# Transformer block with sixteen experts: residual and expert rows summed in the output tensor, expert 1's second weight loaded in the attention

**Profiler page.** How to read it: one execution, slowest core, us unless ns; L and a number is a source line. 1 busy time by engine, 2 the same in 40 slices (tenths; PEclk the granted TensorE clock), 3 DMA queues, 4 the chain that set the end, 5 groups by cost and what they waited for, 6 DMA issues and landing times.

```text
span 694.6 us, 11480 instructions
## 1 busy us (share of the span) xinstructions
PE 659.0 (95%) x4115; PEld 513.7 (74%) x4115; DVE 434.1 (62%) x1050; ACT 284.1 (41%) x686; POOL 102.7 (15%) x107
## 2 busy tenths in 40 slices
PE   6978999999999999999889878999999999999997
PEld 2826677675857766889768776888888888888885
DVE  0047766556565646867675664876767676777763
ACT  0134413222121327532643333555555555555550
POOL 0022020101102000000201550311111111111110
PEclk9899999999999999999999799999999999999999
DMA  8959947244260600121500896988888888888734
GB/s 291 425 201 367 288 201 258 75 182 149 108 239 18 257 1 1 60 102 34 231 1 1 280 312 172 375 297 289 293 287 291 283 285 287 287 284 285 258 90 172
DMA packets 34088, 144.38 MB, mean 208 GB/s; under 512 B 9748, under 2 KB 11668, under 8 KB 27276
## 3 DMA queue, kind: packets, MB, share of 16 engines
q1 hardware_dynamic: 28860, 132.97, 52.4%
q0 software_dynamic: 5200, 11.03, 7.2%
HBM read 123.16 MB, written 21.05 MB: 208 GB/s over the span
## 4 chain that ended last, share of the span: by engine, by line
PE 61%; issue 27%; DVE 7%; POOL 3%; ACT 1%; DMA 1%; POOLq 0%; DVEq 0%; SPq 0%
PE bank L805 21%; PE bank L824 5%; PE bank L814 4%; PE bank L826 4%; PE bank L825 4%; PE bank L424 3%; PE bank L774 2%; PE bank L433 2%; PE bank L760 1%; PE bank L611 1%; POOL x_all L1129 1%; PE bank L612 1%; PE bank L613 1%; POOL rstd L1111 1%; PE bank L535 1%
## 5 line engine op out<-in xcount | busy, mean ns | idle before, releaser
L805 PE MATMUL bank<-scratch,stream 128*128 128x160 f32 x1024 | 145.0, 303 | 3.9 <-DVE scratch L1613 2.3
L805 PEld LDWEIGHTS bank<-scratch,stream 128*128 128x128 f32 x1024 | 142.7, 192 | 6.6 <-DVE scratch L1613 2.6
L1643 DVE TENSOR_TENSOR w2lo<-stream,w2hi 128x512 fp32r<-128x512 f32 x128 | 87.7, 685 | 38.6 <-ACT w2hi L1067 38.5
L1067 ACT ACTIVATE w2hi<-stream 128x512 fp32r<-128x512 f32 x128 | 77.1, 615 | 0.0
L824 PE MATMUL bank<-w2hi,h1hi 128*128 128x512 f32 x128 | 52.1, 407 | 0.4 <-ACT scratch L1073 0.4
L1178 POOL DMA_INDIRECT acc<-late,tokens x15 | 20.3, 1354 | 205.8 <-DVE late L1631 205.8
L1645 DVE TENSOR_TENSOR h1lo<-scratch,h1hi 128x128 fp32r<-128x128 f32 x128 | 37.4, 292 | 21.0 <-ACT h1hi L1075 21.0
L826 PE MATMUL bank<-w2hi,h1lo 128*128 128x512 f32 x128 | 50.1, 391 | 0.0
L825 PE MATMUL bank<-w2lo,h1hi 128*128 128x512 f32 x128 | 49.7, 388 | 0.0
L879 ACT ACTIVATE stage<-bank 128x512 f32<-128x512 f32 x18 | 10.8, 598 | 86.7 <-PE bank L424 84.4
L1111 POOL TENSOR_TENSOR rstd<-ve,mhalf 128x1 f32<-128x1 f32 x24 | 13.2, 549 | 217.2 <-DVE ve L1201 217.2
(11 more groups left out here) (243 smaller groups left out, 1214.8 us busy)
## 6 DMA issues: line engine op xcount, KB each, us to landing
stream<-w SPq DMA_DIRECT2D x32, 2048.0 KB, 8.3
stream<-ctx_tr SPq DMA_DIRECT2D x8, 2048.0 KB, 7.6
stream<-ctx_nat SPq DMA_DIRECT2D x8, 2048.0 KB, 7.7
dispatched<-stageB SPq DMA_DIRECT2D x1, 5120.0 KB, 28.8
late<-dispatched SPq DMA_DIRECT2D x15, 256.0 KB
stream<-wqkv SPq DMA_DIRECT2D x1, 3072.0 KB, 22.9
stage<-phi SPq DMA_DIRECT2D x8, 256.0 KB, 7.4
acc<-x_all SPq DMA_DIRECT2D x1, 2048.0 KB, 7.4
```

Of the source, the lines that this page charges most:

```text
L805: last = nc.tensor.matmul(bank[2 + f % 2][:, 0:CAP], W1[q][:, k, f * P:(f + 1) * P], bufT[q][:, k, :], start=(k == 0), stop=(k == DK - 1))
L1067: nc.scalar.activation(w2hi[:, f, :], W2[q][:, f, :], ACT.Copy).then_inc(s["m_w2hi"], 1)
L1643: v.tensor_tensor(w2lo[:, f, :], W2[q][:, f, :], w2hi[:, f, :].bitcast(F32), ALU.subtract).then_inc(s["m_w2lo"], 1)
```

**Timings so far.**

| what | value |
|---|---|
| median of 3 runs (lowest to highest) | 695.98 us (693.3 to 697.17) |
| profiled execution: its own time, its span | 696.79 us, 694.6 us |
| TensorE matmul, busy share of the span | 659.0 us, 95% |
| VectorE, ScalarE, GpSimd busy | 434.1, 284.1, 102.7 us |
| chain that ended last | PE 61%, issue 27%, DVE 7%, POOL 3% |
| granted TensorE clock at 408 to 417.4 us, 428 to 438.6 us | 1.00, 0.84 |
| DMA engines' busy share at 390 to 400, 400 to 410, 410 to 415 us | 1.02, 1.09, 1.04 |
| TensorE busy at 683.1 to 690 us, 690 to 694.6 us | 6.90, 0.91 us |

**Reference program.**

```python
hidden_after_attn = hidden_states + proj_out
ln2 = _layernorm(hidden_after_attn, ln2_weight, ln2_bias).reshape(-1, H_)
probs = jax.nn.softmax(ln2 @ router_weight.T, axis=-1)
top_p, top_i = jax.lax.top_k(probs, TOP_K)            # E = 16 experts, TOP_K = 2
cap = int(np.ceil(T * TOP_K / E * CAP_FACTOR))        # 160 rows for each expert
...
keep = pos < cap
buf = buf.at[exp_idx, pos_c].add(ln2[tok] * keep[:, None].astype(dtype))
h1 = jax.nn.gelu(jnp.einsum('ech,efh->ecf', buf, moe_w1))   # 512 -> 1024
h2 = jnp.einsum('ecf,ehf->ech', h1, moe_w2)                 # 1024 -> 512
out_ent = h2[exp_idx, pos_c] * (gate * keep.astype(dtype))[:, None]
moe_out = jnp.zeros((T, H_), dtype).at[tok].add(out_ent)
return hidden_after_attn + moe_out.reshape(S_, B_, H_)
...
x = x + _L0_ffn_ref(...)
```

**Patch.** The residual is written to the output tensor itself instead of `acc`; the attention's output is added there in two halves of four tiles each, the first of them issued between GpSimd's normalisation steps; all 16 experts' rows are added there by indirect transfers, and places without a row carry an index out of bounds and are skipped. `combine`, the tables for it, the reading back, the last additions and the last stores go, and the last expert's second layer takes the remainder first as the others do. The load of `W2[1]` is issued at the end of the attention's value step rather than with `W1[1]`. Expert 0's first matmuls wait for one input piece each, and the transposes of expert 1's rows stand ahead of the last three pieces of expert 0's second layer.

```diff
@@ sync
-            sp.dma_start(acc[0:ROWS, :].rearrange("(r p) d -> p r d", p=P), x_all[:, :, :]).then_inc(s["acc_in"], 16)
+            sp.dma_start(out_dram, x_all[:, :, :]).then_inc(s["acc_in"], 16)
             sp.wait_ge(s["c_last"], 3)
             sp.dma_start(W1[0], ...).then_inc(s["w1_in0"], 16)
             sp.dma_start(W2[0], ...).then_inc(s["w2_in0"], 16)
+            sp.wait_ge(s["d_v"], CH)
+            sp.dma_start(W2[1], ...).then_inc(s["w2_in1"], 16)
             sp.wait_ge(s["e_p"], NT)
             sp.dma_start(W1[1], ...).then_inc(s["w1_in1"], 16)
-            sp.dma_start(W2[1], ...).then_inc(s["w2_in1"], 16)
-            sp.wait_ge(s["acc_sum"], 16)
+            sp.wait_ge(s["acc_sum0"], 16)
             sp.wait_ge(s["scattered"], 16 * NT * TOPK)
...
+            sp.wait_ge(s["acc_in"], 16)
             sp.wait_ge(s["rows_out0"], 32 * (E // 2))
-            sp.wait_ge(s["rows_out1"], 32 * (E // 2 - 1))
-            for r in range(NT):
-                sp.dma_start(x_all[:, r, :], acc[r * P:r * P + P, :]).then_inc(s[f"acc_back{r // 4}"], 16)
-            for r in range(NT):
-                sp.wait_ge(s["g_out"], r + 1)
-                sp.dma_start(out_dram[:, r, :], x_all[:, r, :]).then_inc(s["stored"], 16)
-            sp.wait_ge(s["stored"], 16 * NT)
+            sp.wait_ge(s["rows_out1"], 32 * (E // 2))
@@ tensor
-            layer1(0, 0), layer2(0, 0), buf_t(0, 1), layer1(0, 1), buf_t(1, 0), layer2(0, 1)
+            layer1(0, 0, first=True)
+            pe.wait_ge(s["m_act"], FK)
+            pe.wait_ge(s["w2_in0"], 16)
+            remainder(0, 0), main_rows(0, 0, range(5)), buf_t(0, 1), main_rows(0, 0, range(5, FK))
+            layer1(0, 1), buf_t(1, 0), layer2(0, 1)
...
-            layer1(i, 0), buf_t(i, 1), layer2(i, 0), layer1(i, 1), layer2(i, 1, last=True)
-            combine(0, 0), combine(0, 1), combine(0, 2)
-            for r in range(NT):
-                combine(1, r)
-                r + 3 < NT and combine(0, r + 3)
+            layer1(i, 0), buf_t(i, 1), layer2(i, 0), layer1(i, 1), layer2(i, 1)
@@ tensor, layer1
-                    for k in range(DK):
+                    order = (2, 3, 0, 1) if first and f == 0 else range(DK)
+                    for k in order:
+                        if first and f == 0 and k != order[-1]:
+                            pe.wait_ge(s["r_hot"], NT + order.index(k) + 1)
+                        elif first and f == 0:
+                            pe.wait_ge(s["m_bufe"], 1)
@@ gpsimd
-            for r in range(NT):
+            def add_attention(h):
+                at = slice(HT * h, HT * h + HT)
+                pool.wait_ge(s["e_h"], HT * h + HT)
+                pool.wait_ge(s["acc_in"], 16)
+                pool.dma_start(out_dram[:, at, :], z3_all[:, at, :], accum_op=ALU.add).then_inc(s[f"acc_sum{h}"], 16)
+            for r in range(HT + 1):
                 rsqrt("e", r)
-            pool.wait_ge(s["acc_in"], 16)
-            pool.dma_start(acc[0:ROWS, :]..., z3_all, accum_op=ALU.add).then_inc(s["acc_sum"], 16)
-            pool.wait_ge(s["zeroed"], 64)
+            add_attention(0)
+            for r in range(HT + 1, NT):
+                rsqrt("e", r)
+            add_attention(1)
+            pool.wait_ge(s["zeroed"], 32)
...
-            for e in range(E - 1):
+            for e in range(E):
...
-                    out=acc, out_offset=bass.IndirectOffsetOnAxis(ap=tokens[0][:, e:e + 1], axis=0),
-                    in_=rows_out[q][:, 0, :], in_offset=None, compute_op=ALU.add,
+                    out=out_rows, out_offset=bass.IndirectOffsetOnAxis(ap=tokens[0][:, e:e + 1], axis=0),
+                    in_=rows_out[q][:, 0, :], in_offset=None, bounds_check=ROWS - 1, oob_is_err=False, compute_op=ALU.add,
@@ vector
-                for k in range(DK):
+                for k in (2, 3, 0, 1):
                     last = v.tensor_scalar(bufT[0][:, k, :], bank[k][:, 0:CAP], ...)
-                last.then_inc(s["m_bufe"], 1)
+                    last.then_inc(s["m_bufe" if k == 1 else "r_hot"], 1)
...
-            inputs_first(), last_table()
+            inputs_first()
...
-            hot_tables()
...
-            for r in range(NT):
-                dve.wait_ge(s[f"acc_back{r // 4}"], 64)
-                dve.wait_ge(s["c_sum"], r + 1)
-                v.tensor_tensor(x_all[:, r, :], bank[LAST_BANK[r]][:, :], x_all[:, r, :], ALU.add).then_inc(s["g_out"], 1)
```

More of the change, by code:

```diff
@@ L56 @@
 C_TOK = C_IOTA + CAP
-C_DUMP, C_LAST = C_TOK + NT, C_TOK + NT + 2
-C_END = C_LAST + 2
+C_END = C_TOK + NT
 KW = P + HG
@@ L84, in build @@
         dispatched = nc.dram_tensor("dispatched", [SLOTS, DW], F32).ap()
-        acc = nc.dram_tensor("acc", [ROWS + CAP, D], F32).ap()
-        last_dram = nc.dram_tensor("last_dram", [1, ROWS], F32).ap()
         stream = sb("stream", [P, 16384])
@@ L134, in build @@
         WprojLo = over("WprojLo", "late", 4096, [REP, D])
-        hot_last = [over(f"hot_last{i}", "late", 4096 + i * ROWS, [ROWS]) for i in range(2)]
-        last_slots = wloop[:, 4096:4096 + ROWS]
         bufT = [scratch[:, 640 * q:640 * q + 640].rearrange("p (k c) -> p k c", k=DK) for q in range(2)]
@@ L159, in build @@
         z5 = z5w[:, :, 0:D]
-        last_hi = [over(f"last_hi{i}", "qbuf", 2 * i * D, [D]) for i in range(2)]
-        last_lo = [over(f"last_lo{i}", "qbuf", (2 * i + 1) * D, [D]) for i in range(2)]
         h1lo = over("h1lo", "WoutHi_place", 0, [FK, P])
@@ L201, in build @@
         token1 = cst[:, C_TOK:C_TOK + NT]
-        dump = [cst[:, C_DUMP + i:C_DUMP + i + 1] for i in range(2)]
-        last_slot = [cst[:, C_LAST + i:C_LAST + i + 1] for i in range(2)]
         def small(name, n, dt=F32):
@@ L224, in build @@
         top8, idxf = table(3, 0, 64), table(3, 64, 16)
-        topp, pos, slot, keep, t16, slotf, keep_last = (table(3, 256 + 16 * i, 16) for i in range(7))
-        last1 = table(3, 432, 8)
+        topp, pos, slot, keep, t16, slotf = (table(3, 256 + 16 * i, 16) for i in range(6))
         meta = [table(0, 64 * i, 64).rearrange("p (e c) -> p e c", e=E) for i in range(2)]
@@ L252, in build @@
         PROJ_BANK = (6, 7, 0, 1, 0, 1, 0, 1)
-        LAST_BANK = (0, 1, 2, 3, 4, 6, 5, 7)
         def out_bank(c, q):
@@ L277, in build @@
         x_dram = x.rearrange("(r p) d -> p r d", p=P)
-        out_dram = out.rearrange("a b d -> (a b) d").rearrange("(r p) d -> p r d", p=P)
+        out_rows = out.rearrange("a b d -> (a b) d")
+        out_dram = out_rows.rearrange("(r p) d -> p r d", p=P)
         block_ = ctx.enter_context(nc.Block())
@@ L355, in _ @@
                          zeros[:, 0:DW - D].unsqueeze(1).broadcast_to([P, SLOTS // P, DW - D])).then_inc(s["zeroed"], 16)
-            sp.dma_start(acc[ROWS:ROWS + P, :], zeros).then_inc(s["zeroed"], 16)
-            sp.dma_start(acc[ROWS + P:ROWS + CAP, :], zeros[0:REM, :]).then_inc(s["zeroed"], 16)
             sp.dma_start(WrT[:, :, :], wrouter).then_inc(s["wr_in"], 16)
@@ L370, in _ @@
             sp.dma_start(W2[0], w2[0].rearrange("p (f h) -> p f h", f=FK)).then_inc(s["w2_in0"], 16)
+            sp.wait_ge(s["d_v"], CH)
+            sp.dma_start(W2[1], w2[1].rearrange("p (f h) -> p f h", f=FK)).then_inc(s["w2_in1"], 16)
             sp.wait_ge(s["e_p"], NT)
             sp.dma_start(W1[1], w1[1].rearrange("p (k f) -> p k f", k=DK)).then_inc(s["w1_in1"], 16)
-            sp.dma_start(W2[1], w2[1].rearrange("p (f h) -> p f h", f=FK)).then_inc(s["w2_in1"], 16)
-            sp.wait_ge(s["acc_sum"], 16)
+            sp.wait_ge(s["acc_sum0"], 16)
             sp.wait_ge(s["scattered"], 16 * NT * TOPK)
@@ L390, in _ @@
                 sp.dma_start(meta[1][j * REM:j * REM + REM], by_expert[P:CAP]).then_inc(s["meta_in"], 16)
[L391 to L394, removed]
             with sp.Fori(1, E // 2) as i:
@@ L795, in buf_t, with layer1 @@
                 nc.tensor.transpose(bank[1][:, 0:P], rows_in[q][:, 1, 0:P], ident).then_inc(s["m_bufT"], 1)
-            def layer1(i, q):
+            def layer1(i, q, first=False):
                 e = i * 2 + q
-                wait(pe, "m_bufe", e + 1)
+                if not first:
+                    wait(pe, "m_bufe", e + 1)
                 wait(pe, f"w1_in{q}", i * 16 + 16)
@@ L803, in layer1 @@
                         wait(pe, "m_act", e * FK + (f - 1))
-                    for k in range(DK):
+                    order = (2, 3, 0, 1) if first and f == 0 else range(DK)
[4 more added lines that the diff above has]
+                            pe.wait_ge(s["m_bufe"], 1)
                         last = nc.tensor.matmul(bank[2 + f % 2][:, 0:CAP], W1[q][:, k, f * P:(f + 1) * P], bufT[q][:, k, :],
-                                                start=(k == 0), stop=(k == DK - 1))
+                                                start=(k == order[0]), stop=(k == order[-1]))
                     last.then_inc(s["m_l1"], 1)
@@ L815, in remainder, with main_rows @@
                 last.then_inc(s["m_rem"], 1)
-            def main_rows(i, q):
```

(52 more changed lines are left out.)

**Forecast.** TensorE was taken to set the time, except around expert 0 and at the end. Gains of 0.4 + 2.1 + 0.9 + 5.1 = 8.5 us, less 0.8, made 7.7 us: 688.3 us forecast, range 684.5 to 692.5.

**Outcome.** Faster: a run takes 1.0% less time than it did.

| | before | after |
|---|---|---|
| median (lowest to highest, 4 runs each) | 695.88 us (693.3 to 697.17) | 687.71 us (687.34 to 689.97) |
| ratio, 95% interval | | 0.9897 (0.987 to 0.9925) |
| profiled execution: span | 694.6 us | 688.2 us |
| from the first copy of expert 0's inputs to the first transpose for expert 2 | 31.94 us | 28.92 us |
| from that copy to the end of the span | 288.1 us | 282.1 us |

The account below looks back on a forecast made before the run.

Parts of the forecast that it names:

- The end of the kernel: After the last expert's layer (683.1 us): a copy and an adding transfer replace 11.5 us of work, ending at 689.5; 5.1 us gained.
- a cut of 0.8: At the end of the kernel: 0.8 us taken off the summed gain for a transfer that lands somewhat later.
- Expert 1's transposes ahead of three pieces of expert 0's second layer: Around expert 0: 2.1 us of matmuls hide nearly all of VectorE's 2.25 us stretch for expert 1's inputs; 2.1 us gained.
- That expert 1's rows come 2.5 us earlier: Row load behind the scatter, issued at 418.46 us: expected earlier, as weights and half the attention's sum leave the busy stretch.
- Half of the slow clock's 1.9 us back: Expert 1's first layer, 10.67 us against expert 15's 8.81: without the idle time before it, half returns, 0.9 us.
- Expert 0's inputs waited for in four pieces: At expert 0's inputs, a 1.51 us VectorE stretch: pipelining hides three of four 0.14 us matmuls behind the copies; 0.4 us.
- Nothing inside the expert loop: Inside the expert loop: no difference expected.
- The way to a slower kernel: Expert 1's rows late, TensorE idle 6 us or more inside expert 0, last transfers landing in 8.2 us: some 700 us; slower 0.04.

**Why the prediction was right, and where it was not.**

**The measured outcome and its main cause.** The kernel went from 695.88 to 687.71 us. In the profiles 6.0 us of that lie behind the point where expert 0's inputs are copied: 3.0 us at the end of the kernel, where an adding transfer replaced one-hot matmuls, additions and stores, and 3.0 us at experts 0 and 1, where VectorE starts on the inputs earlier. The output path by itself, with everything around expert 0 as before, took 691.87 us and gave those 3.0 us. The remaining 2 us of the medians' difference are not shown to come from the change: the time ahead of that point differs by up to 3.8 us between profiles, and by 2.5 us between two kernels with the same code there. Six more kernels were run, each the changed kernel with a part of it altered. Each one's median, corrected by what its trace lost or gained behind that point, puts the changed kernel at 688.3 to 690.0 us; this is an estimate, and 687.71 us lies below it.

**Total.** 688.3 us was forecast, with a range from 684.5 to 692.5 us; 687.71 us was measured. The sum forecast 7.7 us; its terms measured 6.0 us: 0.8 us instead of 0.4, 2.1 as forecast, 0.1 instead of 0.9, and 3.0 at the end instead of 4.3. That the total came within 0.6 us is luck, since some 2 us that no term stands for made up for what the terms lacked; that the time lies in the range is not, as 6.0 us gained would lie there too.

**The end of the kernel, sized 5.1 us before a cut of 0.8: it gave 3.0.** The step that failed is the price of the new end: the last expert's layer over at 683.1 us, 1.0 us until its rows' transfer is issued, 4.8 us until it lands, 0.6 us for closing. The landing was priced well: 4.6 us in the changed kernel's trace, so the cut of 0.8 us for a late landing wasn't needed. The transfer was issued 1.5 us behind the last matmul, not 1.0; in the changed kernel expert 14's was too (664.39 - 662.89), and why is not shown. The closing was the miss: it took 2.4 us behind the landing, not 0.6, for which the prediction named no row. In the kernel before, the span ended 0.4 us behind the last landing that SyncE waited for (694.2 to 694.6 us). After the change SyncE was ready at 686.1 us, but GpSimd's queue ends with a drain of 6.95 us, which began at 681.0 us, together with its last transfer, and ended at 687.9 us. In the kernel before, the same drain of 6.98 us lay at 667.1 us, hidden under the last expert, since GpSimd had no part in the end. Its length was in the trace of the kernel before, and moving the last transfer to GpSimd moved the drain to the end. With a wait for the landing put ahead of it, the drain took 4.15 us and the end came 2.5 us later, so it isn't a mere shadow of the transfer. The Trainium skill, VectorE: DVE Perf Modes, section "The DRAIN you can't avoid", puts the runtime's boilerplate drains in a kernel's preamble and postamble at about 12 ns on all five engines. SyncE's closing drain of 13 ns is of that size, GpSimd's of 6.95 us and TensorE's of 4.31 us in the same profile are not; they stand at the kernel's own line that closes the program, and whether they are the drains of that sentence is not shown.

**Expert 1's transposes ahead of three pieces of expert 0's second layer, sized 2.1 us: right.** VectorE's copies of expert 1's inputs start 6.5 us behind the end of expert 0's first layer where they started 8.6 us behind it (422.34 - 415.80, 425.63 - 417.01), and TensorE's stop ahead of expert 1 fell from 2.3 to 0.3 us. With the transposes alone put back the kernel lost 2.7 us behind the first input copy.

**That expert 1's rows come 2.5 us earlier: right, and one of the two reasons given was enough.** Their load was issued at 413.66 us instead of 418.46. The prediction named 2 MB of weights and half of the attention's sum, which leave the busy stretch ahead of that load. With only the weights' load put back nothing was lost (28.95 against 28.92 us from the first input copy to expert 2's transposes); with the sum also in one transfer again, 4.3 us were, and the new order gained nothing. So the sum's halves are enough and the early weights are not needed beside them; the early weights without the halves were not run. The DMA engines' busy share at 410 to 415 us fell from 1.04 to 0.34, and the scatter's median landing from 12.9 to 3.3 us, although the weights are issued from SyncE and the sum and the scatter from GpSimd. With only the weights' load, SyncE's, put back, GpSimd's scatter took 7.7 us. The Trainium skill, DMA: Bandwidth & Descriptors, section "Issuing engines are not separate DMA queues", says that such transfers run on the same 16 DMA engines and interleave, whichever engine started them. These traces agree: the move of a SyncE load alone took GpSimd's scatter from 7.7 to 3.3 us. These moves take nothing off the chain by themselves: they decide whether the new order pays.

**Half of the slow clock's 1.9 us back, sized 0.9 us: this step failed, and as a mechanism.** Expert 1's first layer had run slowly behind TensorE's stop, and half of what that cost was to return. The clock did come back: it was granted in full from 422 to 430 us, where the kernel before had 0.56 and 0.59 at 428 to 432 us. But expert 1's first layer, from its first matmul to its end, still takes 10.6 us instead of 10.7 (424.63 to 435.18, 427.92 to 438.59), because TensorE now waits 1.3 us for ScalarE. ScalarE's first GELU of expert 1 stands behind its copies of expert 0's output, and these wait for the gate, which VectorE works out behind expert 1's inputs. In the kernel before, that GELU came as late (3.5 us behind the layer's first matmul, 431.47 - 427.92, against 3.4 us, 428.06 - 424.63), but TensorE recorded no wait for it: at the slow clock it was still busy with the matmuls ahead. With the gate worked out ahead of the inputs, the first layer took 8.96 us and 1.4 us came off. The windows (start and end, us, then busy time of PE, PEld, DVE, ACT and POOL, then the clock) show both sides: in the kernel before the slow clock with TensorE busy throughout, in the changed one the full clock with only 1.07 us of matmuls in 2 us.

```profile
428.00:430.00 2.00, 2.00 (x9) 2.00 (x10) 1.15 (x10) 0.72 (x2) 0.00 (x0) 0.56 1.01 314
430.00:432.00 2.00, 2.00 (x10) 1.99 (x10) 1.93 (x3) 1.97 (x6) 0.00 (x0) 0.59 0.97 356
```

```profile
424.00:426.00 2.00, 1.73 (x12) 1.37 (x11) 1.73 (x12) 0.13 (x1) 0.00 (x0) 1.00 0.95 401
426.00:428.00 2.00, 1.07 (x8) 0.83 (x7) 1.39 (x2) 2.00 (x4) 0.00 (x0) 1.00 1.00 426
```

The wait itself in the changed kernel (us in total, times, longest):

```profile
PE bank L792 <- ACT scratch L1040: 1.3, 1, 1.3
```

**Expert 0's inputs waited for in four pieces, sized 0.4 us: 0.8.** The prediction counted three matmuls of 0.14 us that hide behind the copies. From the first copy to the end of expert 0's first layer 9.7 us passed instead of 10.5 (406.09 to 415.80, 406.49 to 417.01): the first matmul now starts 0.6 us behind the first copy instead of 1.6, and the layer takes 9.1 us instead of 9.0. Where the other 0.4 us come from is not shown.

**Nothing inside the expert loop: right.** Expert 15's first layer takes 8.81 us in both traces, and all of the gain at expert 1 is still there at the last matmul (3.0 us, counted from the first input copy).

**The way to a slower kernel, expert 1's rows too late: real, but not taken.** With the early weights and the halved sum both put back, TensorE waits 1.2 us for expert 1's rows, not the 6 us feared, then 2.7 us for ScalarE, at a granted clock of 0.50 behind. That kernel took 692.64 us, still 3.4 us under the one before, as the gain at the end stayed.

**What to carry to other kernels.**

Before the last work of a kernel is moved to another engine's queue, look up how that queue closes: a drain that was hidden under other engines' work becomes part of the end. A slow-clock stretch is worth giving back only if nothing else is as late as the slow matmuls; follow the next engine's chain (here the gate, ScalarE's copies, the first GELU) through the same microseconds first. And where a reordering needs its data earlier, test the transfers that make room as one piece with it: here the order gained nothing without them.

**What the runs showed of the hardware.**

GpSimd's closing drain took 6.95 to 7.19 us in the seven profiles in which it began together with an indirect transfer, the transfer's own 1.5 us on GpSimd included, and 4.15 us when the transfer had landed before. At the same place ScalarE's took 0.72 us, VectorE's 0.79 to 0.99 us, TensorE's 4.3 us, SyncE's 0.013 us. Why 4.15 us remain with no transfer under way is open, and so is whether the longer drains follow the landing or GpSimd's own last work.

The granted clock fell to its lower level, 1.2 GHz, behind idle times of 2.3 us (0.51 at 426 to 428 us, with the transposes put back) and 2.7 us (0.50 at 432 to 434 us, with the early weights and the halved sum put back), and stayed at 1.00 where the changed kernel stopped for 1.3 us.
